# Key stacks of a decoder's cross attentions filled by three transfers a pair, in another row order, without a second copy of the high part

## The edit

The order of the parts in the stacks is changed. The key stack becomes high, high, high, middle, middle, low in blocks, filled by one transfer for each part whose source is repeated 3, 2 and 1 times, 24 instead of 16 transfers a sequence, and `kparts` loses its second copy of the high part. The queries are stored in the order that answers to it, with three transfers a sequence of 3, 2 and 1 parts in place of two of 3 parts. The bytes stored and stacked are the same, and the number of expansions (six) too.

```diff
-QUERY_STORES = 16 * 2 * GSEQS * LANES
+QUERY_STORES = 16 * 3 * GSEQS * LANES
+PARTS = ((0, 0, 3), (1, 3, 2), (2, 5, 1))
...
 def store_queries(e, stored, t, qx_dram, qx):
     for b in range(GSEQS):
-        for a in range(2):
-            e.dma_start(qx_dram[t * GSEQS + b].rearrange("j (a r c) n -> a j r (c n)", a=2, r=PR)[a],
-                        qx[:, b, 3 * a:3 * a + 3, :, :].rearrange("p c h q -> p (c h q)")).then_inc(stored, 16)
+        for _, c, n in PARTS:
+            e.dma_start(qx_dram[t * GSEQS + b][:, PR * c:PR * (c + n), :].rearrange("j (r c) n -> j r (c n)", r=PR),
+                        qx[:, b, c:c + n, :, :].rearrange("p c h q -> p (c h q)")).then_inc(stored, 16)
...
-        kp = [g.sb(f"kparts{i}", [D, 4, KEYS], BF16) for i in range(2)]
+        kp = [g.sb(f"kparts{i}", [D, 3, KEYS], BF16) for i in range(2)]
...
-        KDMA = 16 * PAIRS
+        KDMA = 16 * 3 * PAIRS // 2
...
-                e.tensor_tensor(kp[b][:, 3, cols], krest[:, :], kp[b][:, 1, cols], ALU.subtract).then_inc(P.sem, P.one(f"l{n}"))
-                e.tensor_copy(kp[b][:, 2, cols], kp[b][:, 0, cols]).then_inc(P.sem, P.one(f"hh{n}"))
-                hold(e, P.sem, P.at(seq, f"hh{n}"))
+                e.tensor_tensor(kp[b][:, 2, cols], krest[:, :], kp[b][:, 1, cols], ALU.subtract).then_inc(P.sem, P.one(f"l{n}"))
+                hold(e, P.sem, P.at(seq, f"l{n}"))
...
             for j in range(PAIRS):
-                for a in range(2):
-                    e.dma_start(ks[b][a * SROWS // 2:(a + 1) * SROWS // 2, j, :],
-                                kp[b][PR * j:PR * (j + 1), a:a + 3, :]).then_inc(k_stacked[b][j // (PAIRS // 2)], 16)
+                for part, c, n in PARTS:
+                    e.dma_start(ks[b][PR * c:PR * (c + n), j, :],
+                                bc(kp[b][PR * j:PR * (j + 1), part, :], n, 1)).then_inc(k_stacked[b][j // (PAIRS // 2)], 16)
```

More of the change, by code:

```diff
@@ L173, in norm_apply @@
                         ALU.mult).then_inc(V.sem, V.one(f"normed{s}"))
-QUERY_STORES = 16 * 2 * GSEQS * LANES
-FACTORS = "x_h x_m x_l x_h2"
+QUERY_STORES = 16 * 3 * GSEQS * LANES
+FACTORS = "x_h x_m x_l x_hm x_mm x_hl"
+PARTS = ((0, 0, 3), (1, 3, 2), (2, 5, 1))
 def round_queries(a, A, P, t, qT, qh, qr, qm):
@@ L199, in expand_queries @@
     hold(e, q_stored, 16 + t * QUERY_STORES)
-    for part, c, n, name, S, after in ((qh, 0, 2, "x_h", A, "q_h"), (qm, 2, 2, "x_m", A, "q_m"),
-                                       (ql, 4, 1, "x_l", P, "q_l"), (qh, 5, 1, "x_h2", A, "q_h")):
+    for c, part, name, S, after in ((0, qh, "x_h", A, "q_h"), (1, qm, "x_m", A, "q_m"), (2, ql, "x_l", P, "q_l"),
+                                    (3, qh, "x_hm", A, "q_h"), (4, qm, "x_mm", A, "q_m"), (5, qh, "x_hl", A, "q_h")):
         hold(e, S.sem, S.at(t, after))
[L203 to L210, removed]
+        if E is P:
+            last = e.tensor_tensor(qx[:, :, c, :, :].rearrange("p b h q -> p h b q"),
+                                   bc(part[:, :].rearrange("p (b q) -> p b q", q=SEQ), 2, 1),
+                                   bc(bc(parity[:, :], GSEQS, 2), SEQ, 3), ALU.mult)
+        else:
+            for h in range(2):
+                last = e.mul(qx[:, :, c, h, :], part[:, :].rearrange("p (b q) -> p b q", q=SEQ), parity[:, h:h + 1])
         last.then_inc(E.sem, E.one(name))
@@ L290, in store_rest @@
                     at = t * LANES + b
-                    hold(e, c["P"].sem, c["P"].at(t, "x_h2"))
+                    hold(e, c["P"].sem, c["P"].at(t, "x_hl"))
                     store_queries(e, q_stored, at, qx_dram, c["qx"])
@@ L521, in cross_attention @@
         k_stacked = [[g.sem(f"k_stacked{i}_half{j}") for j in range(2)] for i in range(2)]
-        P = Steps(g.sem("split_steps"), " ".join(f"rest{n} m{n} l{n} hh{n}" for n in range(KBANKS)))
-        KDMA = 16 * PAIRS
+        P = Steps(g.sem("split_steps"), " ".join(f"rest{n} m{n} l{n}" for n in range(KBANKS)))
+        KDMA = 16 * 3 * PAIRS // 2
         QDMA = 48 if mask_rows is not None else 32
@@ L635, in key_copy @@
             if not (isinstance(seq, int) and seq == 0):
-                e.wait_ge(P.sem, P.at(seq - 1, f"hh{n}"))
+                e.wait_ge(P.sem, P.at(seq - 1, f"l{n}"))
             e.activation(kf[:, n * KB:(n + 1) * KB], bank[MISC][:, 0:KB], ACT.Identity, bias=bk[:, :]).then_inc(S["k_f32"], 1)
@@ L1588, in store_rest @@
                     at = t * LANES + b
-                    hold(e, c["A"].sem, c["A"].at(t, "x_h2"))
+                    hold(e, c["A"].sem, c["A"].at(t, "x_hl"))
                     store_queries(e, q_stored, at, qx_dram, c["qx"])
```

## The program it belongs to

```python
Q = (query @ Wq.T + bq).reshape(B, Nq, H, D).transpose(0, 2, 1, 3)
K = (key @ Wk.T + bk).reshape(B, Nkv, H, D).transpose(0, 2, 1, 3)
V = (value @ Wv.T + bv).reshape(B, Nkv, H, D).transpose(0, 2, 1, 3)
scores = jnp.einsum('bhqd,bhkd->bhqk', Q, K) * SCALE
scores = scores / temperature
attn = jax.nn.softmax(scores, axis=-1)
out = jnp.einsum('bhqk,bhkd->bhqd', attn, V)
```

## Baseline

| what | value |
|---|---|
| time, median of 3 (lowest to highest) | 3390.79 us (3387.59 to 3393.08) |
| span of the profiled execution | 3373.9 us |
| PE / DVE / ACT / POOL busy | 78% / 61% / 42% / 35% |
| 300 to 1300 us (first cross attention): PE busy, DMA share | 940.78 us of 1000, 0.56 |
| 2513 to 2528 us (stacks being filled): PE busy, DMA share | 15.00 us of 15, 0.81 |
| `kstack<-kparts`: transfers, KB each, one issue, issue to landing | 1024, 140.6 KB, 727 ns, 4.1 us (both medians) |
| query stores: transfers of each stage, KB each, one issue | 64, 84.0 KB, 598 ns (median) |
| copy of the high part (L721): GpSimd x186 / VectorE in the first sequence | 751 ns / 0.28 us |

### Its profile

How to read it: one execution, slowest core, us unless ns; L and a number is a source line. 1 busy time by engine, 2 the same in 40 slices (tenths; PEclk the granted TensorE clock), 3 DMA queues, 4 the chain that set the end, 5 groups by cost and what they waited for, 6 DMA issues and landing times. The chain is left out here.

```text
span 3373.9 us, 77071 instructions
## 1 busy us (share of the span) xinstructions
PE 2622.7 (78%) x25656; PEld 1619.0 (48%) x25656; DVE 2072.3 (61%) x4033; ACT 1426.5 (42%) x3034; POOL 1172.3 (35%) x1028
## 2 busy tenths in 40 slices
PE   1101799999999996299526761899999999995896
PEld 0100466666666664155214540566666666663453
DVE  7794577777777775644582221677777777775344
ACT  0100355555555553044212224455555555552342
POOL 3664333333333330099405431333333333320000
PEclk6555799999999997599866665899999999996898
DMA  0001555555565552277210013666555555551212
GB/s 20 22 27 41 114 115 111 113 115 110 116 118 113 112 103 62 63 178 175 70 53 14 16 39 94 119 116 116 112 118 113 113 112 113 113 98 51 84 55 62
DMA packets 238357, 304.48 MB, mean 90 GB/s; under 512 B 107103, under 2 KB 174735, under 8 KB 238271
## 3 DMA queue, kind: packets, MB, share of 16 engines
q1 hardware_dynamic: 238279, 303.50, 42.6%
HBM read 127.79 MB, written 28.17 MB: 46 GB/s over the span
## 5 line engine op out<-in xcount | busy, mean ns | idle before, releaser
L702 DVE TENSOR_REDUCE xa_mx<-bank 112x1 f32<-112x500 f32 x1536 | 1040.6, 678 | 488.1 <-PE bank L597 448.9
L649 ACT ACTIVATE xa_probs<-bank 125x448 f32<-125x448 f32 x1536 | 834.7, 543 | 787.9 <-PE bank L554 787.6
L554 PEld LDWEIGHTS bank<-xa_qstack,xa_kstack 98*125 98x125 bf16 x6144 | 597.4, 138 | 117.1 <-issue 4.6
L597 PE MATMUL bank<-xa_kstack,xa_qstack 98*112 98x500 bf16 x1536 | 645.3, 421 | 5.0 <-issue 4.7
L563 PE MATMUL bank<-xa_probs,xa_v 125*32 125x112 f32 x12288 | 614.9, 272 | 8.9 <-ACT xa_probs L649 7.6
L716 POOL TENSOR_TENSOR xa_krest<-xa_kf,xa_kparts 128x500 f32<-128x500 f32 x186 | 210.7, 1133 | 1142.3 <-DVE xa_kparts L691 1108.4
L554 PE MATMUL bank<-xa_qstack,xa_kstack 98*125 98x112 bf16 x6144 | 596.8, 220 | 0.0
L563 PEld LDWEIGHTS bank<-xa_probs,xa_v 125*32 125x32 f32 x12288 | 244.7, 108 | 279.3 <-ACT xa_probs L649 98.0
L1179 DVE TENSOR_TENSOR ex_weighted<-ex_relu,ex_cB 128x448 f32<-128x448 f32 x264 | 176.9, 671 | 250.6 <-ACT ex_relu L1171 227.2
L597 PEld LDWEIGHTS bank<-xa_kstack,xa_qstack 98*112 98x112 bf16 x1536 | 194.4, 127 | 263.0 <-issue 249.2
L538 PE MATMUL bank<-xa_ctx,xa_wk 128*128 128x500 f32 x384 | 217.8, 650 | 115.2 <-DMA xa_kstack<-in_key_rows 100.8
(11 more groups left out here) (222 smaller groups left out, 2829.1 us busy)
## 6 DMA issues: line engine op xcount, KB each, us to landing
xa_kstack<-xa_kparts SPq DMA_DIRECT2D x1024, 140.6 KB, 4.1
xa_ctx<-in_ctxT SPq DMA_DIRECT2D x64, 750.0 KB, 4.2
ex_cB<-expert_weights SPq DMA_DIRECT2D x68, 448.0 KB, 5.6
xa_qstack<-query_operands SPq DMA_DIRECT2D x64, 168.0 KB
ex_cB<-expert_weights SPq DMA_DIRECT2D x8, 896.0 KB, 4.3
query_operands<-sa_qx SPq DMA_DIRECT2D x64, 84.0 KB
query_operands<-pr_qx SPq DMA_DIRECT2D x64, 84.0 KB
ex_wu<-in_up SPq DMA_DIRECT2D x66, 64.0 KB, 1.8
```

Source lines behind the costliest of these rows:

```text
L554: m = e.matmul(bank[SCORES + k][0:CH, c * Q:(c + 1) * Q], ks[b][:, j, lo:lo + CH], qs[b][:, j, :], start=True, stop=True)
L597: e.matmul(bank[k][0:Q, 0:KB], qs[b][:, j, :], ks[b][:, j, k * KB:(k + 1) * KB], start=True, stop=True).then_inc(S["max_ps"], 1)
L649: e.activation(pt[k][:, :, :], bank[SCORES + k][0:CH, 0:CB * Q].rearrange("p (c q) -> p c q", c=CB), ACT.Exp).then_inc(S["probs"], 1)
L702: e.tensor_reduce(mx3[w % 2][:, k:k + 1], bank[k][0:Q, 0:KB], AX, ALU.max).then_inc(S["bank_max"], 1)
```

## On the chip

Change in run time: +0.93%.

| kernel | median (lowest to highest), us | ratio to before, 95% interval |
|---|---|---|
| before, the runs beside after | 3389.19 (3386.71 to 3393.08) | |
| after | 3418.49 (3414.01 to 3425.53) | 1.0093 (1.0075 to 1.0112) |

The kernel is 29.3 us slower; by the interval the loss lies between 25 and 38 us (0.0075 and 0.0112 of 3389.19). The two profiled executions stand 38.3 us apart (spans 3373.9 and 3412.2 us), because the profiled execution of before was faster than any of its timed runs.

What follows compares the result with a forecast made beforehand. TensorE was taken to limit the cross attentions, SyncE's queue the stage edges. Terms of 11.4, 21.0 and 13.3 us summed to 45.7 us, or 3436 us, lowered to 3432 us; range 3408 to 3450 us.

Steps and rivals of the forecast that it cites:

- The cut: Whole forecast: smaller transfers may be issued somewhat faster than large ones, so 3436 us was lowered to 3432 us.
- End of self attention: Last stores before the next stage: 16 more on SyncE's queue at 0.71 us each add 11.4 us.
- End of the later query stage: Last turn's 16 added stores cost 10.5 us, and ScalarE's wait for the first turn's stores another 10.5: 21.0 us.
- the double payment: Later query stage: first turn's stores also grow by 10.5 us, delaying ScalarE's overwriting of operands, a second 10.5 us.
- Start of each cross attention: First key stack: eight more issues add 7.5 us, three VectorE copies go: 6.6 us net, twice, 13.3 us.
- Inside the attentions: Steady part of cross attentions: 24 issues take about 22.4 us of a 29.3 us period; no stall expected.
- three small transfers are issued in the time of two large ones: Issue time follows a transfer's rows, only copies at the starts are saved: about 3389 us; within 0.2%, chance 0.06.
- a repeated source would make an issue so dear that each sequence stalls: Key stacks: at over 1.05 us an issue, 24 fill the period, above 3450 us; no separate chance given.

## Review

### Why the prediction was right on the whole and where its sum was off

The forecast was slower, 3432 us with a range of 3408 to 3450; measured were 3418.49 us. Direction, place and kind of the loss held: the edges of the stages, where everything waits for SyncE's queue. The sum of 45.7 us, cut to 41 us, was too large against 29.3 us; no term was too small, so nothing offset the excess, and the range was wide enough for it. The cut was made because smaller transfers might be issued faster. For the query stores that is not so, 0.64 to 0.65 us each at either size; for the key transfers it is, 0.80 us in place of 0.93.

**The main cause.** The change stores the query operands of each sequence with three transfers instead of two, and SyncE's one queue issues them while nothing else can go on. With only these stores split in three, and the key side left as it was, the kernel took 3416.07 us against 3387.38 us: 28.7 us (16 to 37 by the interval), as much as the whole change costs. The two stages that store queries grew by 7.5 and 20.0 us in it. With only the key side changed it took 3389.47 us, ratio 1.0004 (0.9991 to 1.0016). That it is the turn at the queue was shown by letting ScalarE's queue issue 16 of the last 48 stores of each of the two stages: 3404.32 us, 14 us back, with the same transfers and bytes. The Trainium skill, "DMA: Bandwidth & Descriptors", section "Issuing engines are not separate DMA queues", says that a second issuing engine saves only the sequencer's time to start a transfer, "which is usually small relative to the DMA itself". The traces agree with the first half. A single issue was short here too, 0.64 us against some 2 us from the last issue to the next stage's first load, but 48 of them stood in a row, 31 us.

**End of self attention: predicted 11.4 us, measured 7.5 us.** The step was to price each of 16 added stores at the mean of the old ones, 22.80 us over 32, or 0.71 us, and to add all of it. That mean held a wait. The 32 stores were two groups of 16, 10.26 and 10.21 us long (0.64 us each), and between them SyncE stood 2.3 us until GpSimd had made the second group's operands. With 24 stores in a group the operands were ready before the first group was through: 48 stores took 30.83 us without a gap. So the 16 added issues took 10.3 us at 0.64 us, 2.3 us of them in place of the old wait, and from the last store's issue to the next stage's first load it took 1.8 us instead of 2.3: 7.5 us.

**End of the later query stage: predicted 21.0 us, measured 19.9 us.** Here the step held, the double payment too. The stage makes its operands in two turns and stores them after each. The last turn's stores went from 20.96 to 31.40 us. ScalarE's wait for the first turn's stores, whose buffer it overwrites, went from 8.1 to 18.0 us, and the last turn's stores began 39.8 us behind those of the first instead of 29.9. With 16 of the last turn's 48 stores on another queue the stage kept 10.8 us of its 19.9, most of it the first turn's part.

**Start of each cross attention: predicted 6.6 us each, 13.3 us in all; measured 2.9 and 1.8 us.** This is the term that was most too large. It took the 0.93 us between issues of the first stack for the price of an issue. With half the bytes in each transfer, 24 issues took 15.25 us, 0.64 us each, and the DMA engines were busy for 0.44 of that time and not for 0.90; by that price the rest of the 0.93 us was the queue being held while the DMA engines moved 140.6 KB a piece. Eight issues more therefore took 4.5 us and not 7.5 us (19.50 against 14.95 us), the removed VectorE copies gave back 0.4 to 0.9 us, and the context load was used 5.3 us after its issue instead of 6.4. Put together, TensorE went on 2.9 us later in the first attention and 1.8 us later in the second of the kernel after, 3.1 and 2.6 us later with the key side alone, and the timed runs allow at most 5.4 us for the whole key side. How much of this is the change's stays open: with the old key side and only the query stores split, TensorE went on 2.8 us later than before in the first attention and 0.5 us earlier in the second.

**Inside the attentions: predicted nothing, measured nothing that can be put to the change.** With 24 issues in 19.1 to 19.3 us a sequence still has its 29.3 to 29.4 us. From the first context wait to its end the first attention took 937.8 us, before 937.9; the second took 940.8 us against 937.9, a step that a kernel with the old key side shows too (940.6 us) and that goes with the moment at which TensorE's clock rises, as the last section shows. GpSimd lost 129 us of busy time; with the copies of the high part put back the kernel took 3419.88 us against 3418.49 us.

**The rivals.** That three small transfers are issued in the time of two large ones came true for neither kind: 48 query stores took 30.83 us where 32 took 22.80 us, and 24 key transfers 19.3 us where 16 took 14.9 us. That a repeated source would make an issue so dear that each sequence stalls fell as well: an issue cost 0.80 us in the mean, and with distinct sources of the same sizes it was the same (19.17 us for 24).

The Trainium skill, "Perfetto Trace Analysis", section "DMA Instruction — HWDGE (DVE, Sync)", says that the reported time of a DMA instruction covers a wait for the descriptor generator and the generation, and not the movement of the data. Read that way, a long issue may hold a wait. The run in which each key transfer moved half the columns agrees, with 0.64 us in place of 0.80 us an issue for the same number of transfers.

The stretches sum to 34.9 us (7.5, 19.9, 2.8 and 4.7), inside the 25 to 38 us of the timed interval. Without the 2.9 us by which the second attention ran longer behind its first wait they are 32.0 us. The 3.3 us that the untouched middle stages add in the trace are not the change's: these stages took between 681.7 and 693.9 us in eight traces of kernels that all leave them alone.

### What to carry to other kernels

Where a stage ends by a barrier behind its stores, the number of transfers in the last turn is paid at the price of one issue each (0.64 to 0.65 us here), less what it fills of a wait that was there, and paid twice where the next turn's producer waits for the same stores. Don't take the price of an added transfer from the mean of a merged row: here one mean held 2.3 us of waiting for GpSimd, and another, of large transfers, waiting for the DMA engines. Ask for the group piece by piece, and read the price where the issues stand back to back and the engines keep up. A copy on an engine that isn't the bottleneck is no payment for more transfers; and if a data order needs more of them, the issues can be shared with the queue of an idle engine.

### What the runs showed of the hardware

The DMA engines were busy for longer with the same bytes. Page part 3, the main queue, of the kernel before; of before with only the query stores split in three; of before with only the key side changed; and of the kernel after with key transfers that read neighbouring parts in place of one repeated part:

```profile
q1 hardware_dynamic: 238279, 303.50, 42.6%
```

```profile
q1 hardware_dynamic: 246983, 303.50, 42.4%
```

```profile
q1 hardware_dynamic: 246471, 303.53, 52.2%
```

```profile
q1 hardware_dynamic: 255175, 303.53, 51.8%
```

The columns are packets, MB and the share of 16 engines' span. The 64 added query stores, with 8,704 more packets, leave the share where it was, within what traces with the same transfers differ by (51.8 to 52.2%); 512 added transfers from one place in the core's memory to another raise the share by 9.6 points. From the shares and spans that is some 10 us of engine time for each added transfer, 0.65 us on each of 16 engines, an estimate. Repeated sources are not the reason, since distinct ones show 51.8%. Whether it is the number of these transfers or the smaller share of each engine in one was not separated.

The time at which TensorE's clock rises moves the attention by some 2.7 us. The windows of the kernel before and then of the one with only the query stores split, behind TensorE's first wait for a context load in the attention (until 383.47 and 394.11 us); columns are the stretch, its length, the busy times of the engines, the granted clock, the DMA share and GB/s:

```profile
383.00:387.00 4.00, 3.53 (x19) 1.45 (x19) 0.33 (x1) 0.00 (x0) 0.00 (x0) 0.50 0.90 173
387.00:391.00 4.00, 4.00 (x51) 2.35 (x51) 2.69 (x7) 2.44 (x6) 1.73 (x2) 0.95 0.85 167
```

```profile
394.00:398.00 4.00, 3.89 (x23) 1.75 (x24) 0.68 (x1) 0.28 (x1) 0.00 (x0) 0.50 0.82 148
398.00:402.00 4.00, 4.00 (x29) 2.07 (x20) 2.12 (x5) 2.17 (x5) 1.73 (x2) 0.50 0.90 158
402.00:406.00 4.00, 4.00 (x42) 2.27 (x42) 2.00 (x5) 1.69 (x4) 1.68 (x2) 0.73 0.66 114
```

In both, the clock stood at its lower level (0.50 is 1.2 GHz) while TensorE waited for loads. In the first it is at 0.95 in the stretch from 387 us, in the second still at 0.50 to 402 us, though the key side is the same code and TensorE was busy for all of the 4 us from 398. From that wait to the end of the attention it took 937.9 us in the first and 940.6 us in the second. The 16 attentions of the eight traces fall in two groups in the same way. In seven the clock rose some 4 us after the wait, and the rest of the attention took 937.7 to 938.2 us; in nine it rose 9 to 11 us after it, and the rest took 940.1 to 941.7 us. So this step goes with the clock. With the old key side the clock rose late in one attention of four, with the new one in eight of twelve; that is too few to tell whether the change has a part in it.
